# Linear attention inside a decoder layer: another order of the matmul groups within a step, transposes and numerators in shared PSUM banks, and a pipeline of four steps instead of six

## The diff under test

The lags become LX, LQ, LF, LS, LC, LY, LW = 1, 2, 2, 3, 4, 4, 4: phi is transposed in the step that projects it, scores have a lag of their own (3), and y is transposed and projected in the step of its numerators. TensorE's step is now: scores (3), state products, numerators, key-value sums (4), q (2), transposes of y (4), k (2), transposes of phi_q (2), v (2), transposes of phi_k (2), out (4). Numerators and key-value sums of a half share one bank (0 or 1), and the transposes use the same two banks; 2 to 5 hold only scores. VectorE's step begins with quotients and running sums, then masks; its quotients wait for the key-value sums too, because they share a bank. ScalarE and GpSimd are reordered to match, the FFN weight's transposes move one step earlier and to another place, and the steps of `a` interleaved with `c` and `b` are two fewer (the query weights' split in `b` is spread differently for it).

```diff
-    for i in range(2):
-        unrolled(a, NTILES, 2 + i, 3 + i, linear_turn)
-        unrolled(c, BATCH, BATCH + 2 + i, BATCH + 3 + i)
-    unrolled(a, NTILES, 4, loop[0], linear_turn)
+    unrolled(a, NTILES, 2, 3, linear_turn)
+    unrolled(c, BATCH, BATCH + 2, BATCH + 4)
+    unrolled(a, NTILES, 3, loop[0], linear_turn)
     turns(eng, a, loop[0], loop[1], NTILES, linear_turn)
     unrolled(a, NTILES, loop[1], NTILES + 1, linear_turn)
     b = cross(eng)
     unrolled(a, NTILES, max(loop[1], NTILES + 1), NTILES + 2, linear_turn)
-    for i in range(4):
-        unrolled(b, NTILES, i, i + 1)
-        unrolled(a, NTILES, NTILES + 2 + i, NTILES + 3 + i, linear_turn)
+    unrolled(b, NTILES, 0, 2)
+    unrolled(a, NTILES, NTILES + 2, NTILES + 3, linear_turn)
+    unrolled(b, NTILES, 2, 3)
+    unrolled(a, NTILES, NTILES + 3, NTILES + 4, linear_turn)
+    unrolled(b, NTILES, 3, 4)
     unrolled(b, NTILES, 4, WARM)
     turns(eng, b, WARM, NTILES, NTILES)
     unrolled(b, NTILES, NTILES, NTILES + 8)
...
-    proj_banks, t_banks, att_banks = bank[6:8], bank[0:2], bank[2:6]
-    num_banks, kv_banks = att_banks[0:2], att_banks[2:4]
-
-
-    LX, LQ, LF, LC, LY, LW = 1, 2, 3, 4, 5, 6
+    proj_banks, num_banks, att_banks = bank[6:8], bank[0:2], bank[2:6]
+    KV_AT = GROUPS * PV
+    t_banks = {"yt": num_banks[0], "phi_q": num_banks[1], "phi_k": num_banks[0]}
+
+
+    LX, LQ, LF, LS, LC, LY, LW = 1, 2, 2, 3, 4, 4, 4
...
-    tr = Ring(t_banks, sem("a_tr_full"), [
-        ("phi_q", LF, phi_qt_done, 1, 1),
-        ("phi_k", LF, phi_kt_done, 1, 1), ("yt", LY, yt_lo_done, 1, 1)])
+    tr = Ring(num_banks, sem("a_tr_full"), [
+        ("yt", LY, yt_lo_done, 1, 1), ("phi_q", LF, phi_qt_done, 1, 1), ("phi_k", LF, phi_kt_done, 1, 1)])
     proj = Ring(proj_banks, sem("a_proj_full"), [
-        ("out", LW, x_out_done, 1, 1), ("q", LQ, pos_done, 2, 1), ("k", LQ, pos_done, 2, 2), ("v", LQ, v_done, 1, 1)])
+        ("q", LQ, pos_done, 2, 1), ("k", LQ, pos_done, 2, 2), ("v", LQ, v_done, 1, 1), ("out", LW, x_out_done, 1, 1)])
...
                 dve.wait_ge(tr.full, tr.filled(t - 2, "yt"))
             cols = slice(8 * j, 8 * j + 8)
             dve.wait_ge(num_full, t.count(2, j + 1))
+            dve.wait_ge(kv_full, t.count(2, j + 1))
             bank = num_banks[j][:, 0:GROUPS * PV].rearrange("p (a c) -> p a c", c=DV)
             dve.tensor_scalar(den[:, cols], bank[:, :, D1], ATTN_EPS, None, ALU.add).then_inc(den_done, 1)
...
             dve.wait_ge(kv_full, t.count(2, j + 1))
-            bank = kv_banks[j][:, 0:2 * DV].rearrange("p (g c) -> p g c", g=2)
+            bank = num_banks[j][:, KV_AT:KV_AT + 2 * DV].rearrange("p (g c) -> p g c", g=2)
...
         def step(s):
-            if s.base is None and s.off == LC:
-                for k in range(KT):
-                    dve.wait_ge(wf_hi_done, k + 1)
-                    dve.tensor_tensor(wf_lo[:, k], att_banks[k][:], wf_hi[:, k].bitcast(F32), ALU.subtract).then_inc(wf_lo_done, 1)
+            for j in range(2):
+                quotient(s - LC, j)
+            for j in range(2):
+                running_sum(s - LC, j)
+            t = s - LS
+            if t.exists():
+                for h in range(HG):
+                    mask_heads(t, h)
             t = s
             if t.exists():
...
                 dve.bn_aggr(moments[:, p], stats[:, p]).then_inc(moments_done, 1)
+            t = s - LQ
+            if t.exists():
+                if t.after(2):
+                    dve.wait_ge(tr.full, tr.filled(t - 2, "phi_q"))
+                phi_sum(t, 0, phi_q[:, t.pair])
+            t = s - LY
+            if t.exists():
+                dve.wait_ge(yt_hi_done, t.count(1, 1))
+                dve.tensor_tensor(yt_lo[:, t.pair], t_banks["yt"][:].rearrange("p (k c) -> p k c", k=KT),
+                                  yt_hi[:, t.pair].bitcast(F32), ALU.subtract).then_inc(yt_lo_done, 1)
+            t = s - LQ
+            if t.exists():
+                if t.after(2):
+                    dve.wait_ge(kv_full, t.count(2, -2))
+                phi_sum(t, 1, phi_k[:, t.pair])
...
+        def transpose_y(t):
+
+            pe.wait_ge(y_done, t.count(2, 2))
+            pe.wait_ge(kv_sum_done, t.count(2, 2))
+            transposes(t, "yt", y[:, t.pair])
+
+        def transpose_queries(t):
+
+            pe.wait_ge(phi_done, t.count(2, 1))
+            if not t.after(1):
                 pe.wait_ge(context["k_done"], 2 * BATCH)
-            if t.base is None and t.off == NTILES - 1 and name == "yt":
-                pe.wait_ge(cross["xt_lo_done"], 1)
-            for k in range(KT):
-                last = pe.transpose(bank[:, k * P:(k + 1) * P], src[:, k * P:(k + 1) * P], ident[:])
-            last.then_inc(tr.full, 1)
+            elif t.after(2):
+                pe.wait_ge(kv_sum_done, t.count(2, -2))
+            else:
+                pe.wait_ge(phi_qt_done, t.count(1))
+            transposes(t, "phi_q", phi_q[:, t.pair])
+
+        def transpose_keys(t):
+
+            pe.wait_ge(phi_done, t.count(2, 2))
+            if t.after(2):
+                pe.wait_ge(yt_lo_done, t.count(1, -1))
+            elif t.after(1):
+                pe.wait_ge(phi_kt_done, t.count(1))
+            transposes(t, "phi_k", phi_k[:, t.pair])
...
         def scores(t):
+
+            pe.wait_ge(phi_kt_done, t.count(1, 1))
+            pe.wait_ge(phi_qt_done, t.count(1, 1))
             if t.after(1):
-                pe.wait_ge(y_done, t.count(2))
+                pe.wait_ge(att_done, t.count(HG))
             else:
-                pe.wait_ge(wf_lo_done, KT)
-            if t.after(1):
-                pe.wait_ge(kv_sum_done, t.count(2))
+                pe.wait_ge(context["v_done"], 2 * BATCH)
...
+            wait_apart(pe, v_done, t.count(1, 1), pe_passed)
...
-            if s.base is None and s.off == LC:
-                transpose_ffn_weight()
-            t = s - LC
-            if t.exists() and t.after(1):
-                attention_scores(t)
-            t = s - LW
-            if t.exists():
-                pe.wait_ge(yt_lo_done, t.count(1, 1))
-                project(t, "out", yt_hi, yt_lo, 3)
-            t = s - LF
-            if t.exists():
-                pe.wait_ge(phi_done, t.count(2, 2))
-                transposes(t, "phi_q", phi_q[:, t.pair])
-            t = s - LQ
-            if t.exists():
-                pe.wait_ge(xt_lo_done, t.count(1, 1))
-                project(t, "q", xt_hi, xt_lo, 0)
-            t = s - LC
-            if t.exists() and not t.after(1):
-                attention_scores(t)
-            t = s - LF
-            if t.exists():
-                transposes(t, "phi_k", phi_k[:, t.pair])
-            t = s - LQ
-            if t.exists():
-                project(t, "k", xt_hi, xt_lo, 1)
+            t = s - LS
+            if t.exists():
+                scores(t)
             t = s - LC
             if t.exists():
                 state_products(t)
@@ -680,18 +677,34 @@
                     numerators(t, j)
                 for j in range(2):
                     key_values(t, j)
-            t = s - LY
-            if t.exists():
-                pe.wait_ge(y_done, t.count(2, 2))
-                transposes(t, "yt", y[:, t.pair])
             t = s - LQ
             if t.exists():
+                pe.wait_ge(xt_lo_done, t.count(1, 1))
+                project(t, "q", xt_hi, xt_lo, 0)
+            if (s - LY).exists():
+                transpose_y(s - LY)
+            t = s - LQ
+            if t.exists():
+                project(t, "k", xt_hi, xt_lo, 1)
+            if (s - LF).exists():
+                transpose_queries(s - LF)
+            if s.base is None and s.off == FFN_WEIGHT:
+                transpose_ffn_weight()
+            t = s - LQ
+            if t.exists():
                 project(t, "v", xt_hi, xt_lo, 2)
+            if (s - LF).exists():
+                transpose_keys(s - LF)
+            if s.base is None and s.off == FFN_WEIGHT:
+                pe.wait_ge(wf_lo_done, KT)
+            t = s - LW
+            if t.exists():
+                pe.wait_ge(yt_lo_done, t.count(1, 1))
+                project(t, "out", yt_hi, yt_lo, 3)
```

More of the change, by code:

```diff
@@ L267, in linear_attention_phase @@
     wo_raw = [stage[:, 1], stage[:, 0]]
-    proj_banks, t_banks, att_banks = bank[6:8], bank[0:2], bank[2:6]
-    num_banks, kv_banks = att_banks[0:2], att_banks[2:4]
-    LX, LQ, LF, LC, LY, LW = 1, 2, 3, 4, 5, 6
+    proj_banks, num_banks, att_banks = bank[6:8], bank[0:2], bank[2:6]
+    KV_AT = GROUPS * PV
+    t_banks = {"yt": num_banks[0], "phi_q": num_banks[1], "phi_k": num_banks[0]}
+    LX, LQ, LF, LS, LC, LY, LW = 1, 2, 2, 3, 4, 4, 4
+    FFN_WEIGHT = LS
     x_loaded = [sem(f"a_x_loaded{i}") for i in range(2)]
@@ L381, in step @@
                                        ALU.mult).then_inc(kv_prev_done, 1)
+            t = s - LW
+            if t.exists():
+                pool.wait_ge(res_loaded[t.pair], t.halves(16, 16))
```

(193 more changed lines are left out.)

## The computation

```python
# 16 heads of 32; T is cut into chunks of 128 rows
q, k, v = x @ Wq.T, x @ Wk.T, x @ Wv.T            # x already layer-normed
phi_q, phi_k = elu(q) + 1, elu(k) + 1
kv = einsum('bhncd,bhnce->bhnde', phi_k, vh)      # state of a chunk
S_prev = cumsum of kv over earlier chunks; Z_prev = the same of phi_k.sum
A = tril(phi_q @ phi_k.T)                         # scores inside a chunk
num = A @ vh + phi_q @ S_prev
den = A.sum(-1) + phi_q @ Z_prev + EPS
y = (num / den) @ Wp.T + bp
```

## The kernel as it stood

| what | before |
|---|---|
| measured time, median of 3 | 2689.34 us |
| profiled execution: its own time / its span | 2690.11 us / 2688.3 us |
| PE busy over the span | 2631.1 us (98%) |
| DVE / ACT / POOL busy over the span | 1690.2 / 1463.6 / 1325.9 us |
| first and last write of `a_x_out` (64 of them) | start at 271.1 and 1283.9 us |

### Its profile

One profiled execution on the slowest core, in us unless ns is written; L12 is line 12 of the kernel. 1 busy time (PEld: TensorE's weight loads), 2 busy tenths in 40 slices (PEclk: granted clock), 3 DMA queues, 4 the chain that ended last, 5 costly groups with the idle time before them and its releaser, 6 DMA issues. The chain is left out here.

```text
span 2688.3 us, 83112 instructions
## 1 busy us (share of the span) xinstructions
PE 2631.1 (98%) x31126; PEld 2179.6 (81%) x31126; DVE 1690.2 (63%) x3549; ACT 1463.6 (54%) x3850; POOL 1325.9 (49%) x1727
## 2 busy tenths in 40 slices
PE   8998999999999999998899999999999999999997
PEld 6886788888888888887788888888888888888885
DVE  5664554455554455544577777777777777777765
ACT  4434444443334443334677666666667666666662
POOL 3452221112211112213577777777777777777764
PEclk9999999999999999999999999999999999999999
DMA  5443222111112111112111111111111111111100
GB/s 158 130 146 105 79 80 74 65 62 62 62 64 73 66 62 62 62 56 69 55 43 37 53 59 50 50 35 50 50 50 35 52 59 50 50 35 50 50 25 32
DMA packets 88491, 168.73 MB, mean 63 GB/s; under 512 B 17728, under 2 KB 17728, under 8 KB 88032
## 3 DMA queue, kind: packets, MB, share of 16 engines
q1 hardware_dynamic: 88416, 167.76, 19.2%
HBM read 118.25 MB, written 49.48 MB: 62 GB/s over the span
## 5 line engine op out<-in xcount | busy, mean ns | idle before, releaser
L1375 ACT ACTIVATE stage<-bank,b_shift,b_q_inv 128x121 f32<-128x121 f32 x1024 | 450.7, 465 | 65.9 <-DVE b_shift L1533 65.9
L1252 POOL TENSOR_TENSOR stage<-stage,b_inv 128x484 f32<-128x484 f32 x256 | 259.3, 1022 | 292.9 <-DVE b_inv L1542 292.7
L378 POOL TENSOR_TENSOR a_kv_prev<-a_kv_sum,a_own_head 128x132 f32<-128x132 f32 x128 | 54.5, 446 | 705.8 <-DVE a_kv_sum L510 518.1
L1386 ACT ACTIVATE b_pt<-bank 121x512 f32<-121x512 f32 x256 | 139.6, 599 | 198.1 <-PE bank L1571 198.1
L1375 ACT ACTIVATION_READ_ACCUMULATOR stage<-bank,b_shift,b_q_inv 128x1 f32 x1024 | 223.0, 218 | 0.0
L1528 DVE TENSOR_REDUCE b_top<-bank 128x4 f32<-128x484 f32 x256 | 168.5, 658 | 76.4 <-PE bank L1591 76.4
L1270 POOL TENSOR_TENSOR b_q_inv<-b_q_sum,half 128x16 f32<-128x16 f32 x64 | 213.7, 3339 | 0.0
L214 PE MATMUL bank<-wo_hi,b_ot_hi 128*128 128x512 f32 x512 | 213.6, 417 | 0.0
L214 PE MATMUL bank<-b_wq_hi,xt_hi 128*128 128x512 f32 x512 | 212.1, 414 | 0.0
L214 PE MATMUL bank<-wo_hi,b_ot_lo 128*128 128x512 f32 x512 | 203.1, 397 | 0.0
L214 PE MATMUL bank<-wo_lo,b_ot_hi 128*128 128x512 f32 x512 | 201.7, 394 | 0.0
(11 more groups left out here) (205 smaller groups left out, 7548.1 us busy)
## 6 DMA issues: line engine op xcount, KB each, us to landing
x_t<-in_x_cols SPq DMA_DIRECT2D x64, 256.0 KB, 2.7
x_in<-in_x SPq DMA_DIRECT2D x64, 256.0 KB, 3.0
a_x_res<-in_x SPq DMA_DIRECT2D x64, 256.0 KB, 3.4
x_scratch<-a_x_out SPq DMA_DIRECT2D x64, 256.0 KB, 2.0
x_in<-x_scratch SPq DMA_DIRECT2D x64, 256.0 KB, 2.7
b_x_res<-x_scratch SPq DMA_DIRECT2D x64, 256.0 KB, 2.9
out<-b_y_out SPq DMA_DIRECT2D x64, 256.0 KB, 2.0
keys_scratch<-c_kt SPq DMA_DIRECT2D x16, 488.0 KB, 5.9
```

The lines of the kernel that those rows point to most:

```text
L378: pool.tensor_tensor(kv_prev[:, 2 * j:2 * j + 2].rearrange("p g (h c) -> p g h c", h=HP), kv_sum[:, j].unsqueeze(2).broadcast_to([P, 2, HP ...
L1252: pool.tensor_tensor(prob[:, t.pair, slots, 0:KEYS], prob[:, t.pair, slots, 0:KEYS], inv[:, t.pair, slots].unsqueeze(2).broadcast_to([P, 4 ...
L1375: act.activation(prob[:, t.pair, n, 0:KEYS], heads.bank(t, f"sim{g}")[:, (n - 4 * g) * KPAD:(n - 4 * g) * KPAD + KEYS], ACT.Exp, bias=shif ...
L1386: act.activation(pt[0:KEYS, 4 * j:4 * j + 4], tr.bank(t, f"pt{j}")[0:KEYS, :].rearrange("p (h c) -> p h c", h=4), ACT.Copy).then_inc(pt_do ...
```

## On the chip

Slower: a run takes 0.57% more time than it did.

| | before | after |
|---|---|---|
| measured time, median | 2688.93 us (4 runs) | 2704.05 us (4 runs, 2702.22 to 2707.51) |
| ratio, 95% interval | | 1.0057 (1.0045 to 1.0068) |
| profiled execution: its own time / its span | 2690.11 / 2688.3 us | 2702.82 / 2701.1 us |
| PE busy over the span | 2631.1 us | 2633.7 us |

The change makes the kernel 15 us slower, 0.57%. The profiled executions are 12.8 us apart in span.

A forecast was written before the change was run, and what follows sets the result against it. TensorE was taken to bound the steady stretch of linear attention. Seams saving 6 to 12 us and phi_q waits costing 6 to 19 about cancel, ends 0 to 5 us slower: likeliest 2690 us, range 2674 to 2708.

The forecast's parts named there:

- The seams between groups: Steady steps: removing seams around the scores and ahead of state products saves 0.1 to 0.2 us a step, 6 to 12 us.
- The wait for phi_q in the steady step: phi_q ready 9.3 us into the step, weight loads there at 9.2: waits 0.1 to 0.3 us a step, 6 to 19 us.
- The other new chains: Chains of phi_k, y and the scores' operands: half a microsecond or more to spare.
- The start of the phase: No term of its own; the forecast's only figure for the ends was 0 to 5 us slower.
- The end of the phase: y goes from numerators to projection in one step without q and k as cover: about 3 us twice.
- the set-off against it: Idleness already there, 4.8 us in one 10 us window, stands against y's waits; ends 0 to 5 us slower.
- The rival named: VectorE's chain runs 0.4 us later than summed: 2708 us; no chance of its own, any slower result 0.40.

## Review

### Why the prediction was off in its centre, and what the time is made of

The time, 2704.05 us, lies inside the range of 2674 to 2708 us, but the forecast was no change, at 2690 us, and the kernel became 0.57% slower.

**Main cause.** The shorter pipeline put two chains into the step that makes their data, and each held up TensorE. First, phi_q: its sum stood on VectorE behind quotients, masks and the statistics of the newest tile, and TensorE transposes it in the same step. With the statistics alone moved behind the sums, the changed kernel took 2689.98 us, 14.1 us less. Second, y: in the last two steps it has to go from numerators through quotients, transposes and split into the output projection with no projections of q and k in between. With transposes and split of y left out for the last two tiles, the changed kernel took 2695.13 us, 8.9 us less. Both edits together took 2680.02 us, 24.0 less. Against these 23 or 24 us stands a gain of the new order, about 0.13 us in each step (16.13 us before, 16.00 with the statistics moved), an estimated 7 to 8 us over some 60 steps. Cost less gain is 15 to 17 us, and 15.1 were measured. The steady steps were as long as before (16.12 and 16.13 us), so the whole net loss lies at the two ends of the phase.

**The seams between groups: right.** The prediction gave 0.1 to 0.2 us a step for putting scores directly ahead of state products. Measured 0.13 us, visible only once the wait for phi_q was taken away. The trace shows the seam that went: over 46 steps, TensorE's weight loads stood idle for 16.2 us ahead of the scores and for 16.2 us ahead of the state products before the change, and with the statistics moved for 16.4 us ahead of the scores alone.

**The wait for phi_q in the steady step: right in mechanism and size.** The prediction had phi_q ready 9.3 us into the step, needed at about 9.2, at a cost of 0.1 to 0.3 us. The terms it named add up to 9.17 and 9.12, so the forecast 9.3 and 9.2 hold a little more than was said. It was ready at 9.49, and the last matmul of k started at 9.29; the first quotient began 3.5 us into the step and not 3.2, and the rest of the chain was as summed to 0.1 us or so. TensorE's weight loads waited 0.30 us, but a step grew only by 0.11 us. In the kernel with the statistics moved the load starts 0.23 us ahead of its matmul, and most of that lead was lost for little. Gain and cost did cancel: 16.13 and 16.12 us. The other new chains held TensorE up in no steady step, as forecast. So the steady stretch, some 50 of 64 steps, came out as it was forecast.

**The start of the phase: the step that failed.** The prediction summed VectorE's chain from a steady step and put both ends together at 0 to 5 us slower, with no term for the start; with the steady steps equal, the ends came out some 15 us slower. At the start the statistics do not merely take their time, they wait for the load of their tile, 3.0 us at the first one. For the first tile's phi_q TensorE waited 6.6 us (3.2 us was its wait ahead of the first transposes before), for the second's 0.7, and later three times for about 1.1 us. In these three the statistics waited 0.4 to 0.5 us for their load, and the sum itself took 0.7 us longer than its 0.69. The five waits are 10.6 us in all. The trace of before had the sign of it, the wait ahead of the first transposes and statistics that sat idle for a load for 2.3 and 4.5 us, and the prediction did not use it. The start, up to 420 us, had 4.3 us more idle time than before. With the statistics moved it had 8.3 us less than that, which is 4.1 us less than before: the new order by itself makes the start shorter too.

**The end of the phase: the chain was right, the set-off against it wrong.** The prediction saw y's chain without cover, about 3 us twice; the four waits were 7.3 us. It then let idleness that was already there swallow part of it. It did not: taking the waits away returned 8.9 us. The longest of the other waits, for cross attention's first input, ended at 1252.9 us, and y's chain starts behind it, with numerators that TensorE itself has yet to compute (from 1257.1 us), so the one could not cover the other. That wait even grew from 1.9 to 4.9 us. The prediction also had no term for the clock behind the new waits: the projection's matmuls came 0.43 us apart for a while instead of 0.23, at a granted clock of 0.66 from 1260 to 1270 us.

**The rival named.** "VectorE's chain runs 0.4 us later than summed" would have given 2708 us. The time came near that, but not by that way: in the steady step the chain was 0.2 us later, and cost 0.11. That the time lies inside the range is in part luck, as the range was made for steady steps and the loss came from the ends.

### What to carry to other kernels

When a stage is moved into the step that feeds it, look at everything ahead of the feeding operation in its engine's queue, and above all at what can wait for a load: put that behind whatever the bottleneck engine waits for. Steady steps forecast only themselves; the first and last steps of a software pipeline need a sum of their own, since they have less of other tiles' work between producer and consumer, and here they decided the sign. Idle time that is already there covers a new wait only if the awaited work can go on during it: ask where the new chain starts. Here it started behind the old wait, and both were paid.

### What the runs showed of the hardware that was not expected

**VectorE's sum doubled beside GpSimd's addition.** The phi_q sum, with both inputs in SBUF, normally takes 0.69 us. Three times in the changed kernel it took 1.37 to 1.43 us, each time started while GpSimd's 128x512 addition into `a_x_res`, also from SBUF, was running; in all three it ended 0.54 to 0.55 us after GpSimd's. One sum, for example, ran from 285.07 to 286.50 us, and GpSimd's addition from 284.68 to 285.96. In the steady steps GpSimd's addition falls beside the masks, which read PSUM and keep their 2.47 us. The Trainium skill, page "SBUF — State Buffer", section "Who interferes with whom", says that a VectorE instruction with two SBUF inputs contends with a GpSimd instruction that reads SBUF; its summary has the one issued second blocked until the first finishes. The trace agrees nearly: 0.89 us of the 1.43 lie beside GpSimd's instruction, and the other 0.54 are somewhat less than the sum's own 0.69. With the statistics moved, the sum of the same tile started first and kept its 0.69 us, and GpSimd's addition, begun 0.47 us later, took 1.37 us instead of 1.28. The change did not bring this in: in the kernel before, six of VectorE's splits of x (0.69 us each as a rule) took 1.67 or 1.68 us beside a 128x512 subtraction on GpSimd, and ended 0.54 or 0.55 us after it.

**A late weight load costs less than it waits.** With its weight load held up for 0.30 us, the stretch from the last matmul of k to the first of v took 0.67 us (708.11 to 708.78). With the statistics moved it took 0.58, by this timeline of that kernel:

```profile
713.00 0.39 PE L215 MATMUL bank<-wk_hi,xt_lo 128*128 128x512 f32 x1
713.23 0.60 PE L576 MATMUL bank<-ident,a_phi_q 128*128 128x128 f32 x4
713.58 0.47 PE L215 MATMUL bank<-wv_hi,xt_hi 128*128 128x512 f32 x1
```

That is 0.09 of the 0.11 us by which the steps differ.

**Waits that lower the clock cost more than their length.** With the four waits of y taken away (7.3 us), the profiled span fell by 8.9 us, though about 2 us of new waits came in their place: 22 projection matmuls at the lower level became 12.

**What stays open.** The two executions' waits for which the profile shows no releaser ("issue") among the first and last steps differ (8.2 us in two of them before, 5.1 us after, between 200 and 420 us). No run isolated them. No run isolates either why cross attention's first input is waited for 3 us longer. The trace shows where its time goes: in the changed kernel its statistics start at 1248.67 us, directly behind an output addition that waited 4.6 us for TensorE, and the seven small steps on GpSimd that follow end at 1252.3; before the change those steps were done at 1238.4 us.
